# Last layer of a four-layer conditional network: expert weights fetched per batch and used as plain f32 stationary blocks

**Profile.** One profiled execution on the slowest core, in us unless ns is written; L12 is line 12 of the kernel. 1 busy time (PEld: TensorE's weight loads), 2 busy tenths in 40 slices (PEclk: granted clock), 3 DMA queues, 4 the chain that ended last, 5 costly groups with the idle time before them and its releaser, 6 DMA issues.

```text
span 827.3 us, 14161 instructions
## 1 busy us (share of the span) xinstructions
PE 817.5 (99%) x3976; PEld 687.6 (83%) x3977; DVE 588.3 (71%) x1214; ACT 464.1 (56%) x834; POOL 17.9 (2%) x49
## 2 busy tenths in 40 slices
PE   9999999999999999999999999999999999999996
PEld 7888888888888888888888888888899888888885
DVE  6987777777877777787778777787744544555555
ACT  6665555555555555565555556555665455454544
POOL 1200000000000000000000000010021000000000
PEclk9999999999999999999999999999999999999999
DMA  8001001001001001000000300000112000000001
GB/s 303 3 1 39 0 1 40 1 0 41 0 0 38 1 0 38 2 1 38 1 0 3 126 0 0 1 0 0 51 52 76 27 1 1 2 26 0 26 1 52
DMA packets 13073, 20.60 MB, mean 25 GB/s; under 512 B 2410, under 2 KB 7634, under 8 KB 12882
## 3 DMA queue, kind: packets, MB, share of 16 engines
q1 hardware_dynamic: 12866, 19.69, 7.2%
q10 hardware_dynamic: 144, 0.26, 0.1%
HBM read 17.84 MB, written 2.10 MB: 24 GB/s over the span
## 4 chain that ended last, share of the span: by engine, by line
PE 98%; DVE 1%; DMA 0%; ACT 0%; issue 0%; DVEq 0%
PE psG L852 11%; PE psG L853 11%; PE psG L854 11%; PE psU L853 10%; PE psU L852 10%; PE psU L854 10%; PE psY L853 9%; PE psY L854 9%; PE psY L852 9%; PE psY L1020 3%; PE psY L926 3%; PE psX L1010 2%; PE psX L935 1%; DMA xT<-in_xt 0%; PE psX L1058 0%; DVE w L837 0%
## 5 line engine op out<-in xcount | busy, mean ns | idle before, releaser
L350 ACT ACTIVATE act<-psG 128x512 f32<-128x512 f32 x288 | 172.2, 598 | 243.9 <-PE psG L854 243.9
L566 DVE TENSOR_TENSOR hid<-act,psU 128x512 f32<-128x512 f32 x288 | 197.7, 686 | 123.1 <-ACT act L350 117.5
L519 DVE TENSOR_TENSOR rbuf<-hid,rbuf 128x512 fp32r<-128x512 f32 x288 | 196.9, 684 | 0.0
L356 ACT ACTIVATE rbuf<-hid 128x512 fp32r<-128x512 f32 x288 | 179.5, 623 | 2.5 <-DVE hid L566 1.3
L852 PE MATMUL psY<-rbuf 128*128 128x512 f32 x288 | 112.0, 389 | 0.0
L853 PE MATMUL psY<-rbuf 128*128 128x512 f32 x288 | 112.0, 389 | 0.0
L854 PE MATMUL psY<-rbuf 128*128 128x512 f32 x288 | 112.0, 389 | 0.0
L852 PE MATMUL psG<-xhi,rbuf 128*128 128x512 f32 x287 | 112.0, 390 | 0.0
L853 PE MATMUL psG<-xhi,rbuf 128*128 128x512 f32 x287 | 111.9, 390 | 0.0
L854 PE MATMUL psG<-xlo,rbuf 128*128 128x512 f32 x287 | 111.8, 390 | 0.0
L853 PE MATMUL psU<-xhi,rbuf 128*128 128x512 f32 x287 | 111.7, 389 | 0.0
(11 more groups left out here) (158 smaller groups left out, 975.6 us busy)
## 6 DMA issues: line engine op xcount, KB each, us to landing
raw<-in_wsets SPq DMA_DIRECT2D x9, 768.0 KB, 4.5
raw<-in_Wi SPq DMA_DIRECT2D x10, 256.0 KB, 2.6
wcat<-in_W SPq DMA_DIRECT2D x32, 64.0 KB, 1.8
xT<-in_xt SPq DMA_DIRECT2D x7, 256.0 KB, 5.9
out_x<-h SPq DMA_DIRECT2D x6, 256.0 KB, 2.0
woe<-in_wo_t SPq DMA_DIRECT2D x5, 256.0 KB, 5.2
exT<-in_ex_t SPq DMA_DIRECT2D x1, 1024.0 KB, 10.2
raw<-in_wsets SPq DMA_DIRECT2D x2, 256.0 KB, 3.9
```

The source lines that it names most:

```text
L350: sc.activation(act[:, c % 2, :], psG[c % 2][:, :], ACT.Silu).then_inc(silu_done, 1)
L356: sc.activation(ring((s - 1) // FC % 2, k, 0), hid[:, k, :], ACT.Copy).then_inc(hi_done, 1)
L519: ve.tensor_tensor(dst, value, hi.bitcast(F32), ALU.subtract).then_inc(done, 1)
L566: ve.tensor_tensor(hid[:, c, :], act[:, c % 2, :], psU[c % 2][:, :], ALU.mult).then_inc(mul_done, 1)
```

**Old kernel.**

| what | value |
|---|---|
| median of three runs | 828.02 us (828.01 to 829.07) |
| profiled execution, its time / its span | 829.05 us / 827.3 us |
| TensorE busy | 817.5 us, 99% |
| VectorE, ScalarE busy | 588.3 us (71%), 464.1 us (56%) |
| chain that ended last, TensorE's share | 98% |
| granted TensorE clock, 8 to 815 us | 1.00 |
| longest single wait of TensorE, 590 to 828 us | 0.3 us |
| TensorE busy, 650 to 815 us (last layer) | 164.9 of 165 us |
| DMA share, rate, 650 to 815 us | 0.03, 11 GB/s |
| rate in the first fortieth of the span | 303 GB/s |
| `turn` transposes (L1010) | 128, 19.2 us busy |
| `z` transposes (L1058) | 24, 3.6 us busy |
| second layer, fc1: first of its three matmuls / second (mean) | 473 / 390 ns |
| weights `wo` (256 KB each, five queued together), issue to landing | 5.2 us |

**Reference program.**

```python
x = x + moe(x)        # 8 experts and a shared one, 128 -> 512 -> 128, all on every batch, weighted
x = x + concat(h @ fc2 + b, h @ experts_w[i1].T + be[i1])   # h = gelu(x @ fc1.T + b1), 512 wide
x = x + x @ W[i2] + b[i2]                                   # one of 64 matrices per batch
# last layer: 5 experts, one chosen per batch by i3
def ffn(x, wi0, wi1, wo): return (gelu_tanh(x @ wi0) * (x @ wi1)) @ wo
share  = ffn(x, sWi0, sWi1, sWo)
expert = ffn(x, Wi0[i3], Wi1[i3], Wo[i3])                   # per batch
w = softmax(relu(concat(expert[:, 0], share[:, 0]) @ g0) @ g1)
x = x + expert * w[:, 0] + share * w[:, 1]                  # w is one pair per batch
```

**Modification.** The five split experts, their copies to hi and lo, the identity and every transpose are gone. For each batch the expert's three matrices are fetched as one block of 768 KB into one of four slots (two of them the former staging buffers), and a slot is refilled when its downward product is done. The expert's inward product has 128 x 128 blocks of weights as stationary operand in plain f32 and the batch's 128 tokens as the moving one: 8 matmuls of 128 columns in place of 6 of 512. Its result has features on the partitions and goes downward without a turn. The mix and the output have numbers on the partitions; the host turns the output back. The gate's column for the experts is read from SBUF, and its first two matmuls stand in step 6 and not 7. In the second layer the four fc1 products of a group use four banks and stand together, ahead of the group's downward products.

```diff
+        def eb(j):
+
+            return raw[:, j, :] if j < 2 else ebuf[:, j - 2, :]
+
...
-            def load_piece(half, e, free):
...
+            def load_expert(b, j, free):
+                n = sp.value_load(idxs[0:1, 2, b], min_val=0, max_val=E3 - 1)
                 if free is not None:
...
+                    sp.wait_ge(e_done, free)
+                sp.dma_start(eb(j), w3[bass.ds(n, 1)].rearrange("a p f -> (a p) f")).then_inc(eb_in[j], 16)
...
+            for j in range(GB):
+                if j == 0:
+                    sp.wait_ge(wlo_done, 3 * (ROUNDS + 1))
+                load_expert(bass.ds(j, 1), j, None)
...
+            def load_experts(p, count):
+                for i in range(count):
+                    load_expert(bass.ds(8 * p + (GB + i), 1), i % GB, 8 * p + (i + 1))
...
             def finish_pair(p):
-                sp.wait_ge(e_out, 2 * p + 2)
-                sp.dma_start(e0r[:, :], esb[0:1, bass.ds(p % 2 * 2, 2), :, :].rearrange("o a j n -> o (a j) n")) \
...
...
+            load_experts(0, 2 * GB)
+            with sp.Fori(1, NPAIR - 1) as p:
+                load_experts(p, 2 * GB)
+                finish_pair(p - 1)
+            load_experts(NPAIR - 1, GB)
+            finish_pair(NPAIR - 2)
...
             def gate_columns(p):
 
+                pair = bass.ds(p % 2 * 2, 2)
                 ve.wait_ge(s_out, 2 * p + 2)
-                ve.tensor_copy(gS[:, :], ssb[:, bass.ds(p % 2 * 2, 2), :, 0:1].rearrange("p a j n -> p (a j n)")) \
-                    .then_inc(gate_dve, 1)
-                ve.wait_ge(gate_pe, 3 * p + 1)
-                ve.tensor_copy(gE[:, :], psX[1][:, 0:2 * GB]).then_inc(gate_dve, 1)
-
-            def gate_relu(p, ps=psX[1]):
-                ve.wait_ge(gate_pe, 3 * p + 2)
-                ve.tensor_scalar(ghid[:, :], ps[:, 8:8 + 2 * GB], 0.0, None, ALU.max).then_inc(gate_dve, 1)
-
-            def gate_max(p, ps=psX[1]):
-                ve.wait_ge(gate_pe, 3 * p + 3)
-                ve.tensor_copy(glog[:, :, :], ps[:, 16:16 + 4 * GB].rearrange("p (a b) -> p a b", a=2)) \
+                ve.tensor_copy(gS[:, :], ssb[:, pair, :, 0:1].rearrange("p a j n -> p (a j n)")).then_inc(gate_dve, 1)
+                ve.wait_ge(e_out, 2 * p + 2)
+                ve.tensor_copy(gE[:, :], esb[:, pair, :, 0:1].rearrange("p a j n -> p (a j n)")).then_inc(gate_dve, 1)
+
+            def gate_relu(p):
+                ve.wait_ge(gate_pe, 2 * p + 1)
+                ve.tensor_scalar(ghid[:, :], psX[1][:, 8:8 + 2 * GB], 0.0, None, ALU.max).then_inc(gate_dve, 1)
...
@@ -742,14 +690,13 @@
 
             def mix_expert(p, a):
 
-                ve.wait_ge(z_ready, 2 * p + a + 1)
+                ve.wait_ge(z_done, 8 * p + 4 * (a + 1))
 
                 reach(ve, out_sem[a], 16 * p)
                 for j in range(GB):
                     n = a * GB + j
                     ve.scalar_tensor_tensor(out=osb[:, a, j, :], in0=of_pair(esb, p, a, j), scalar=gw[:, 0, n:n + 1],
-                                            in1=psX[1][:, j * P:(j + 1) * P],
-                                            op0=ALU.mult, op1=ALU.add).then_inc(o_done, 1)
...
             def last_downs():
...
-                    if kind == "down":
-                        down(0, TL0 + c)
-                        continue
-
-                    pe.wait_ge(*((silu_done, TL0 - 1 + c) if c < 2 else (gelu_done, c - 1)))
-                    three(psG[c % 2][:, :], *fc1(c), xhi[:, 0:GT], xlo[:, 0:GT], True, True).then_inc(fc_ready, 1)
+                for c in range(FC):
+
+                    pe.wait_ge(*((silu_done, TL0 - 1 + c) if c < 2 else (mul_done, TL0 - 3 + c)))
+                    three((psG + psU)[c][:, :], *fc1(c), xhi[:, 0:GT], xlo[:, 0:GT], True, True).then_inc(fc_ready, 1)
+                for c in range(FC):
+                    down(0, TL0 + c)
 
             def l1_slot(g, half, p):
                 for c in range(FC):
                     if c == 0:
                         pe.wait_ge(x1lo, g)
 
-                    reach(pe, gelu_done, 4 * g + (c - 1))
-                    three(psG[c % 2][:, :], *fc1(c),
+                    reach(pe, gelu_done, 4 * g + (c - 3))
+                    three((psG + psU)[c][:, :], *fc1(c),
                           xhi[:, bass.ds(g * GT, GT)], xlo[:, bass.ds(g * GT, GT)], True, True) \
                         .then_inc(fc_ready, 1)
+                for c in range(FC):
                     l1_down(g - 1, 1 - half, c)
                 if not isinstance(g, int):
                     l2(g - 2, half, p)
@@ -974,18 +912,16 @@
                     l1_slot(2 * p + half, half, p)
 
 
-            def expert_of(g, j):
-                return pe.value_load(idxs[0:1, 2, bass.ds(4 * g + j, 1)], min_val=0, max_val=E3 - 1)
-
-            def expert_in(g, half, j):
-
-                n = expert_of(g, j)
-                mhi, mlo = xs_hi[:, half, j * P:(j + 1) * P], xs_lo[:, half, j * P:(j + 1) * P]
+            def expert_in(g, j):
+
+                pe.wait_ge(eb_in[j], 16 * g + 16)
+                xb = xT[:, bass.ds(g * GT + j * P, P)]
                 for bank_, w, free, done in ((psG, 0, gelu3, g3), (psU, 1, mul3, u3)):
                     reach(pe, free, 8 * g + (2 * j - 1))
-                    whi = rbuf[:, bass.ds(n * EXP_STEP + (EXP_AT + w * 2 * F), F)]
-                    wlo = rbuf[:, bass.ds(n * EXP_STEP + (EXP_AT + w * 2 * F + F), F)]
-                    three(bank_[0][:, :], mhi, mlo, whi, wlo, True, True).then_inc(done, 1)
+                    for c in range(FC):
+                        at = w * F + c * P
+                        mm = pe.matmul(bank_[0][:, c * P:(c + 1) * P], eb(j)[:, at:at + P], xb, start=True, stop=True)
+                    mm.then_inc(done, 1)
 
             def shared_in(g, half, c):
                 for bank_, q, free, done in ((psG, 0, gelu3, g3), (psU, 1, mul3, u3)):
@@ -1002,77 +938,52 @@
                            c == 0, c == FC - 1)
                 mm.then_inc(d_done, 1)
 
-            def turn(g, j):
+            def expert_down(g, j):
 
                 pe.wait_ge(mul3, 8 * g + (2 * j + 1))
-                reach(pe, t_out, 4 * g + j)
-                for c in range(FC):
-                    mm = pe.transpose(psX[0][:, c * P:(c + 1) * P], hid[:, 2 * j % 4, c * P:(c + 1) * P],
-                                      ident[:, :])
-                mm.then_inc(t_ready, 1)
-
-            def expert_down(g, j):
-                n = expert_of(g, j)
-                pe.wait_ge(t_out, 4 * g + (j + 1))
                 if j == 0:
                     reach(pe, e_out, g)
                 for c in range(FC):
-                    mm = pe.matmul(psY[1][:, j * P:(j + 1) * P], hT[:, j % 2, c * P:(c + 1) * P],
-                                   woe[:, bass.ds(n, 1), c, :].rearrange("p a n -> p (a n)"),
-                                   start=c == 0, stop=c == FC - 1)
+                    at = 2 * F + c * P
+                    mm = pe.matmul(psY[1][:, j * P:(j + 1) * P], eb(j)[:, at:at + P],
+                                   hid[:, 2 * j % 4, c * P:(c + 1) * P], start=c == 0, stop=c == FC - 1)
                 mm.then_inc(e_done, 1)
 
-            def gate_shared(p, ps=psX[1], steps=2):
-
-                pe.wait_ge(gate_dve, GATE_STEPS * p + steps)
-                pe.matmul(ps[:, 8:8 + 2 * GB], g0s[:, 1, :], gS[:, :], start=True, stop=False)
-
-            def gate_expert(p, ps=psX[1]):
+            def gate_hidden(p):
+
                 pe.wait_ge(gate_dve, GATE_STEPS * p + 2)
-                pe.matmul(ps[:, 8:8 + 2 * GB], g0s[:, 0, :], gE[:, :], start=False, stop=True).then_inc(gate_pe, 1)
-
-            def gate_logits(p, ps=psX[1]):
+                pe.matmul(psX[1][:, 8:8 + 2 * GB], g0s[:, 1, :], gS[:, :], start=True, stop=False)
+                pe.matmul(psX[1][:, 8:8 + 2 * GB], g0s[:, 0, :], gE[:, :], start=False, stop=True).then_inc(gate_pe, 1)
+
+            def gate_logits(p):
 
                 pe.wait_ge(gate_dve, GATE_STEPS * p + 3)
                 for a in range(2):
-                    mm = pe.matmul(ps[:, 16 + a * 2 * GB:16 + (a + 1) * 2 * GB], g1b[:, a, :], ghid[:, :],
+                    mm = pe.matmul(psX[1][:, 16 + a * 2 * GB:16 + (a + 1) * 2 * GB], g1b[:, a, :], ghid[:, :],
                                    start=True, stop=True)
                 mm.then_inc(gate_pe, 1)
 
             def mix(p, half, k):
                 if (half, k) == (0, 6):
-                    pe.wait_ge(e0_in, 16 * p + 16)
-                    reach(pe, o_done, 8 * p)
-                    pe.matmul(psX[1][:, 0:2 * GB], e0r[:, :], ident[0:2 * GB, 0:2 * GB], start=True,
-                              stop=True).then_inc(gate_pe, 1)
-                if (half, k) == (0, 7):
-                    gate_shared(p)
-                    gate_expert(p)
+                    gate_hidden(p)
                 if (half, k) == (1, 0):
                     gate_logits(p)
-                for a in range(2):
```

(158 more changed lines are left out.)

24 lines of the change are left out of this document (removed).

**Outcome.** New time over old: 0.9967, so close to no change.

The kernel takes 826.14 us (median of seven runs, 824.74 to 826.43) against 828.82 us before (seven runs, 827.91 to 829.47). The ratio is 0.9967, with a 95% interval of 0.9957 to 0.9976. The forecast was 817.5 us: the direction holds, a quarter of the gain came. Executions of one kernel scatter by some 2 us, so the median of the kernel before lies between 828.0 and 829.1 us from one session to the next.

The account below looks back on a forecast made before the run. TensorE was taken to bound the kernel, busy for 817.5 of 827.3 us. The terms summed to -21.0 + 10.6 = -10.4 us, giving 817.5 us, with 814.5 to 821.5 us as the range.

Parts of the forecast that it names:

- the expert's new inward products: Last layer, TensorE: eight new inward blocks take about 1.62 us against 1.39, 0.23 us more, times 32 batches, +7.4 us.
- The turns: Experts of the last layer, TensorE: the turn leaves, 0.44 us each, 31 times, -13.6 us.
- The step that failed: Pricing of the last layer's inward blocks: a plain f32 product of four blocks takes 0.81 to 0.89 us.
- the price of a change from f32 to fp32r: Second layer: first fp32r matmul after f32 takes 0.08 us more; grouping removes three changes in seven slots, -1.7 us.
- The closing stretch: After the last slot: two turns of 0.43 us and the wait on the turned copy go, about -1.9 us.
- The new wait before the gate's first matmuls: Last layer, gate moved up behind expert_down: TensorE idles 1.05 us for VectorE's column copies, three times, +3.2 us.
- The turns of the mix: Last layer, TensorE: six sets of four z turns give about 0.4 us each, -2.4 us.
- The transfers stayed hidden: Expert weights: 768 KB per batch lands in 4.5 us, a slot lies free some 11 us, so transfers were expected hidden.
- The rival: Weight transfers queue: at 5.2 us each, 28 reloads lose 0.7 us apiece, 831 us; slower by over 0.2% had 0.06.

**Why the prediction was wrong.**

**Main cause.** The kernel became 2.7 us faster where 10.4 us were forecast, mainly because the expert's new inward products cost TensorE 1.78 us per batch, not 1.62 as was reckoned. Over the old 1.39 us that is 0.39 us, 32 times, 12.5 us. The turns (four transposes of a batch's hidden values) that they made needless were worth 0.44 us each, 14.1 us. So the exchange of six fp32r matmuls and a turn for eight plain f32 matmuls, the core of the change, is nearly even: a plain pair of steps, one batch's expert and a quarter of the shared network, went from 4.82 to 4.77 us. Runs show both halves. With only the turns left out of the kernel before, and the downward product moved so that nothing waited for it, a pair took 4.38 us and the kernel 816.7 us against 828.3 us. With one of the two new inward products issued a second time a pair took 5.67 us in place of 4.77, and the kernel 853.8 us in place of 826.1.

**The step that failed.** The prediction read "0.81 to 0.89 us" for a plain f32 product, which is four matmuls of 128 columns, and reckoned the two new inward products of a batch with the lower end. That is the distance from a product's start to that of an fp32r matmul behind it, and it is short by 0.08 us, which shows as the longer first fp32r matmul (0.32 us to the next start where 0.23 is usual). Both inward products are followed by f32 work and take 0.89 us each, as the downward product ahead of a turn already did in the kernel before (696.03 to 696.92 us), and a row of four such products in the second layer takes 3.57 us, four times that. The term of the inward products was undersized by 5.1 us (12.5 against 7.4). The Trainium skill's page "FP8 and Floating Point Precision", section "TensorE Precision Notes", has true FP32 as four passes through the array; with the warm spacing of 55.8 ns for 128 columns in the Trainium skill's page "TensorE: Matmul & The Clock Gate", section "Wait — 56ns, not 53.3ns?", that makes an estimate of 0.22 us a matmul and 0.89 us for four. The traces here agree: 0.89 us.

**The same 0.08 us counted a second time.** The prediction saw it as the price of a change from f32 to fp32r and expected 1.7 us from grouping the matmuls by kind in the second layer. One group's work there (a slot) took 7.21 us before and 7.22 after. With the second layer alone put back as before, the kernel took 826.4 us and a slot 7.23 us. What the layer did give lies at its start, where its first slots took 11.65 us and not 12.11, and 12.13 us with the layer put back; the prediction had nothing for that.

**The closing stretch.** The forecast was 1.9 us less behind the last group, since the last lo split would then end last. It became 0.99 us shorter. Up to the gate's first matmul it is 1.43 us shorter: the turns are gone, and TensorE waits 0.90 us for the lo split, as forecast, and 0.97 us for the gate's columns. From there to the end it is 0.44 us longer, as the last four matmuls of the gate, its logits, took 1.02 us at a clock that had fallen, where 0.54 us stood before; with the same waits they took 0.61 us in two other profiled executions. Besides, one downward product moved from the end into the first group of the layer, where it costs 0.89 us, and the prediction's sum had no term for that. By these rows it would about have fitted into the 0.90 us wait at the end; no run tried it.

**What held.** The new wait before the gate's first matmuls, which the change moves up one step, was forecast at 1.05 us, three times; their pair of steps went from 5.68 to 6.19 us, and with these matmuls put back one step it took 5.14 us, with the kernel at 822.8 us. The turns of the mix cost 0.44 us a set in the trace of before (a pair with one took 5.26 us and not 4.82), 2.6 us for six against the forecast 2.4. The transfers stayed hidden: 768 KB landed in 4.4 to 4.5 us per batch, no wait of TensorE names them, and with all 28 reloads left out the kernel took 826.0 us. The rival, that the transfers queue and the kernel takes 831 us, did not happen, nor did the 145 GB/s slow the products.

**The account.** The forecast was 10.4 us less, the profiled spans differ by 2.7. The inward products take 5.1 us of the gap, the second layer's supposed changes of kind 1.7, the closing stretch with the moved product about 1.8, and 0.5 us were lost ahead of the second layer. That last one need not be the change's: in the profiled executions of the kernel after and of the runs made from it, the second layer's first matmul began anywhere from 591.6 to 593.3 us. Against these stand some 0.9 us that the starts of the second and of the last layer gave. The sum comes to 2.2 us less; 0.3 of the other 0.5 us are the terms of the mix and the gate, a little larger and smaller than forecast, and 0.2 us stay unassigned.

**What to carry to other kernels.**

Price a matmul by the distance between starts inside a run of its own kind, not by the distance to a neighbour of another kind: the end of the one shows up in the other, and a difference at a border is easily counted twice. When products are exchanged for cheaper bookkeeping (turns, splits), compare the whole step before and after; here 0.39 us of new arithmetic was paid for 0.44 us of turn. When a small product is moved up, look at what the engine that feeds it is doing just then: one step later the gate's matmuls cost no wait, and that alone was worth some 3 us, about as much as the whole change gave.

**What the runs showed of the hardware.**

At the end of the kernel after, the granted clock fell while the gate was still at work. Busy time by stretch (PE, PEld, DVE, ACT, POOL, each with its count, then granted clock, DMA share, GB/s):

```profile
814.00:815.00 1.00, 0.37 (x4) 0.37 (x4) 0.25 (x2) 0.29 (x1) 0.00 (x0) 1.00 0.00 0
815.00:816.00 1.00, 0.74 (x6) 0.65 (x5) 0.17 (x1) 0.00 (x0) 0.00 (x0) 0.63 0.00 0
816.00:818.00 2.00, 0.52 (x3) 0.43 (x2) 1.01 (x7) 0.21 (x1) 0.00 (x0) 0.50 0.00 0
```

The logits in its timeline:

```profile
815.50 1.02 PE L962 MATMUL psX<-ghid,g1b 128*128 128x8 f32 x4 [0.26 <-DVE ghid L647]
816.56 0.17 DVE L651 COPY glog<-psX 128x16 f32<-128x16 f32 x1 [1.11 <-PE psX L962]
```

TensorE had been idle for 0.90 us waiting for its last lo split and 0.97 us waiting for the gate's columns, and from 815 us on the clock goes from 1.00 to 0.50, the lower of its two levels, 1.2 GHz. From the start of the logits to the copy of their result it takes 1.06 us; before, with the turns filling those gaps at a clock of 1.00, it was 0.58 us:

```profile
818.68 0.54 PE L1038 MATMUL psY<-ghid,g1b 128*128 128x8 f32 x4
819.26 0.17 DVE L700 COPY glog<-psY 128x16 f32<-128x16 f32 x1 [0.70 <-PE psY L1038]
```

The gaps do not settle it alone. Five profiled executions have them, the kernel after and four runs made from it. In three the logits took 1.02 us, but in two, with the gate's matmuls put back and with an inward product issued twice, 0.61 us, as the clock there fell only behind them (put back: logits at 812.00 us, granted clock 1.00 until 814 us). So work taken off the end of a kernel can leave gaps behind which the rest runs slower, here by 0.4 to 0.5 us in some executions; what decides when the clock falls is not shown. The Trainium skill's page "TensorE: Matmul & The Clock Gate", section "What's actually happening", describes the lower clock as the default state that activity lifts; these rows agree, with 1.00 falling to 0.50 where TensorE had less to do.

Of the transfers: 24.0 MB moved in the last layer in 165 us, half of the DMA engines' time in some stretches (0.51 at 166 GB/s from 675 to 700 us), and the matmuls that read the same SBUF got no longer: an inward product took 0.89 us with the reloads and without them.
